# Weight stores moved from GpSimd's queue to ScalarE's in larger pieces, FFN transposes moved into the next group's first matmul, and other buffer rings

### Which function is being tuned?

```python
xn = _layernorm(x)
# attention: q, k, v = xn @ W_q, xn @ W_k, xn @ W_v; rope on q and k; causal softmax(q k^T / sqrt(D)) v @ W_o
def weight_quant(w):
    scale = 1.0 / jnp.clip(jnp.mean(jnp.abs(w)), 1e-05)
    return jnp.clip(jnp.round(w * scale), -1.0, 1.0) / scale
def bitlinear158(x, w, b):
    xq = act_quant(rms_norm(x))        # rows rounded to integers of at most 127
    wq = weight_quant(w)
    return jnp.einsum('bsd,od->bso', xq, wq) + b
h = silu(bitlinear158(xn, w1, b1))
h = gelu(h, approximate=False)
h = layer_norm(h, ln_g, ln_b)
return x + attention(xn) + bitlinear158(h, w2, b2)
```

### What was edited?

The rounded weights now go out from ScalarE's queue, two pieces at a time (256 KB), and the two buffers `O8` are twice as large. W_o is laid out in device memory so that a piece of 1 MB is one contiguous block. The last part of `pass2`, the eight units of transposes, is no longer advanced in `ffn2` but in the `ffn1` that follows, one unit every second step; for the last group it stays in `ffn2`, from step 27 on. The ring W2 has 4 buffers instead of 5, GB 4 instead of 3, BS 3 instead of 2, XR 3 instead of 4. The small tiles DT, NBM, LB, CC, SS, DQ, D2 and HS have moved. `tick` in the first stage has slightly different rates. Left out of the diff: the declarations of the small tiles and buffers that only moved.

```diff
@@ -289,14 +293,17 @@
 
         def sign(n):
             _, wi, u = units[n]
-            b = u % 2
-            t = self.sgn8(self.O8[b], self.WS[n % 4], self.nmag, d[n], sto.get(b))
-            sto[b] = self.dma(POOL, f"bo{b}",
-                              self.wq_scr[wi][u // 4][:, (u % 4) * 1024:(u % 4 + 1) * 1024],
-                              self.O8[b], t)
-            self.wq_tok[wi][u // 4].append(sto[b])
+            b = u // 2 % 2
+            t = self.sgn8(self.O8[b][:, u % 2 * 1024:(u % 2 + 1) * 1024], self.WS[n % 4], self.nmag,
+                          d[n], sto.get(b), *self.o8_w)
+            self.o8_w = ()
             self.wait(ACT, t)
             load(n + 4)
+            if u % 2:
+                sto[b] = self.dma(ACT, f"bo{b}",
+                                  self.wq_scr[wi][u // 4][:, b * 2048:(b + 1) * 2048].bitcast(U8),
+                                  self.O8[b].bitcast(U8), t)
+                self.wq_tok[wi][u // 4].append(sto[b])
             self.bg_end = [t, *sto.values()]
 
         for n in range(4):
@@ -501,12 +508,13 @@
             if s == 3:
                 next(self.bg)
             elif s > 3:
-                self.tick(1.0 if s < 64 else 2.2)
+                self.tick(1.1 if s < 64 else 2.0)
         while self.bg_n < 128:
             next(self.bg)
         self.pair_t, self.rope_t, self.ko_st, self.xn_st, self.xqt_st = pair_t, rope_t, ko_st, xn_st, xqt_st
         e = [rope_mul[93], rope_mul[94], rope_mul[95]]
         self.bank = [e[0], e[0], e[1], e[1], e[2], e[2], tp_free[0], tp_free[1]]
+        self.o8_w = (e[0],)
         st.close()
 
 
@@ -532,16 +540,13 @@
             return
         p = self.order.pop()
         dst = self.U[slot]
-        if kind == "v":
-            tok = self.dma(POOL, f"uw{slot}", dst, self.wv_in[e], *waits)
+        if kind != "x":
+            src = self.wv_in[e] if kind == "v" else self.wo_in[4 * e + q]
+            tok = self.dma(POOL, f"uw{slot}", dst, src, *waits)
         else:
-            src = self.xn_scr if kind == "x" else self.wo_in
-            src = src[4 * q:4 * q + 4, :, e * 512:(e + 1) * 512].rearrange("k p c -> p k c")
+            src = self.xn_scr[4 * q:4 * q + 4, :, e * 512:(e + 1) * 512].rearrange("k p c -> p k c")
             dst = dst.rearrange("p (k c) -> p k c", k=4)
-            if kind == "x":
-                waits = (*waits, *(self.xn_st[4 * q + z] for z in range(4)))
-            eng, sem = (SP, f"u{slot}") if kind == "x" else (POOL, f"uw{slot}")
-            tok = self.dma(eng, sem, dst, src, *waits)
+            tok = self.dma(SP, f"u{slot}", dst, src, *waits, *(self.xn_st[4 * q + z] for z in range(4)))
         self.u_at[p], self.u_ld[p] = slot, tok
 
 
@@ -704,22 +710,20 @@
         Q2T = [self.at(f"Q2T{i}", 64 * 256, BF16, R2 + 32 * KB * i) for i in range(2)]
         QB = [self.at(f"QB{i}", 2048, BF16, R2 + (64 + 4 * i) * KB) for i in range(2)]
         JK = self.at("JK", 1024, BF16, R4)
-        DQ = self.at("DQ", 16, F32, R4 + 2 * KB)
-        D2 = self.at("D2", 16, F32, R4 + 2 * KB + 64)
-        HS = [self.at(f"HS{i}", 32, F32, R4 + 2 * KB + 128 + 128 * i) for i in range(2)]
+        DQ, D2, HS = self.DQ, self.D2, self.HS
         XQ = [self.at(f"XQF{i}", D, BF16, R4 + (4 + 4 * i) * KB) for i in range(2)]
         B1 = [self.at(f"B1_{i}", 512, F32, R4 + (12 + 2 * i) * KB) for i in range(2)]
         BA = [self.at(f"BA{i}", 512, F32, R4 + 16 * KB + 2 * KB * i) for i in range(2)]
         B2 = self.at("B2", 512, F32, R4 + 16 * KB)
         XR = [self.at(f"XR{i}", 512, F32, o) for i, o in
-              enumerate((R2 + 64 * KB, R2 + 66 * KB, R4 + 12 * KB, R4 + 14 * KB))]
-        BS = [self.at(f"BS{i}", 512, F32, R2 + (68 + 2 * i) * KB) for i in range(2)]
+              enumerate((R2 + 64 * KB, R4 + 12 * KB, R4 + 14 * KB))]
+        BS = [self.at(f"BS{i}", 512, F32, R2 + (66 + 2 * i) * KB) for i in range(3)]
         W1A = [self.at(f"W1A{i}", 4096, FP8, o) for i, o in
                enumerate((R2 + 64 * KB, R2 + 68 * KB, R3 + 24 * KB, R3 + 28 * KB))]
         W1B = [self.at(f"W1B{i}", 4096, FP8, BG + 2 * KB + 4 * KB * i) for i in range(4)]
-        W2 = [self.at(f"W2_{i}", 4096, FP8, R3 + 4 * KB * i) for i in range(5)]
-        GB = [self.at(f"GB{i}", 1024, F32, R3 + (20 + 4 * i) * KB) for i in range(3)]
-        NW2 = 5
+        W2 = [self.at(f"W2_{i}", 4096, FP8, R3 + 4 * KB * i) for i in range(4)]
+        GB = [self.at(f"GB{i}", 1024, F32, R3 + (16 + 4 * i) * KB) for i in range(4)]
+        NW2 = 4
 
         f1_free = {0: self.bank[2], 1: self.bank[3]}
         tp_free = [self.bank[0], self.bank[1]]
@@ -866,7 +870,7 @@
                 u = {i: self.stt(hc[i], hc[i], HS[i % 2][:, 16:17], GB[gbuf(n)], ALU.subtract,
                                  ALU.mult, rstd_t[i], gb_ld[n]) for i in grp}
                 gb_free[gbuf(n)] = u[grp[1]]
-                nxt = 2 if g == 0 else 3
+                nxt = 2 if g == 0 else 4
                 if n + nxt < 16 or g:
                     gbload(n + nxt)
                 u = {i: self.stt(hc[i], hc[i], HS[i % 2][:, 20:21], GB[gbuf(n + 1)], ALU.mult, ALU.add,
@@ -896,8 +900,6 @@
                 s_t[i] = self.ts(hs[:, 27:28], hs[:, 26:27], hs[:, 24:25], 127.0, ALU.mult,
                                  ALU.mult, a)
             yield "normed"
-            for _ in range(2):
-                yield
             units = [(i, q) for q in range(4) for i in grp]
             qt = {}
 
@@ -911,7 +913,7 @@
                 h_free[i % 2, q] = qt[u]
             quant(0)
             quant(1)
-            yield
+            yield "ready"
             for u in range(8):
                 i, q = units[u]
                 n = nq[0] + u
@@ -930,9 +932,12 @@
                 if u < 6:
                     quant(u + 2)
                 yield
+                if g < 7:
+                    yield
             nq[0] += 8
 
         def ffn2(g, fill):
+            at = None
             for e in range(4):
                 for rz in range(8):
                     k = 32 * g + 8 * e + rz
@@ -955,7 +960,10 @@
                                                BA[n % 2], y_t[n])
                             baload(n + 2)
                     w2load(k + NW2)
-                    next(fill, None)
+                    if at != "ready" or (g == 6 and 8 * e + rz > 26):
+                        at = next(fill, None)
+                        if g == 6 and at is None:
+                            at = "ready" if 8 * e + rz > 18 else None
             q2_pe[g] = pe
 
         xload(0)
@@ -978,9 +986,9 @@
         def xrload(n, *w):
             if n < 64:
                 e, i = cells[n]
-                xr_ld[n] = self.dma(SP, f"xr{n % 4}", XR[n % 4],
-                                    self.x_in[2 * i][:, e * 512:(e + 1) * 512], xr_free.get(n - 4), *w)
-        for n in range(4):
+                xr_ld[n] = self.dma(SP, f"xr{n % 3}", XR[n % 3],
+                                    self.x_in[2 * i][:, e * 512:(e + 1) * 512], xr_free.get(n - 3), *w)
+        for n in range(3):
             xrload(n, f1_end, b1_free[15])
         gbload(0, f1_end)
         gbload(1, f1_end)
@@ -997,13 +1005,13 @@
                             self.u_ld[p], av_ev[i // 4], yp_free[bk], sig=(v == 15 or i == 15))
                 if i == 15 and v % 4 == 3:
                     self.fetch(self.u_at[p], t)
-            yp_free[bk] = self.tt(BS[n % 2], YP[bk], XR[n % 4], ALU.add, t, xr_ld[n],
-                                  b_st.get(cells[n - 2][::-1] if n > 1 else None), f1_end)
+            yp_free[bk] = self.tt(BS[n % 3], YP[bk], XR[n % 3], ALU.add, t, xr_ld[n],
+                                  b_st.get(cells[n - 3][::-1] if n > 2 else None), f1_end)
             xr_free[n] = yp_free[bk]
-            a = self.tt(BS[n % 2], BS[n % 2], B2, ALU.add, yp_free[bk], b2_ld)
-            b_st[i, e] = self.dma(SP, f"bs{n % 2}", self.base_scr[i][:, e * 512:(e + 1) * 512],
-                                  BS[n % 2], a)
-            xrload(n + 4)
+            a = self.tt(BS[n % 3], BS[n % 3], B2, ALU.add, yp_free[bk], b2_ld)
+            b_st[i, e] = self.dma(SP, f"bs{n % 3}", self.base_scr[i][:, e * 512:(e + 1) * 512],
+                                  BS[n % 3], a)
+            xrload(n + 3)
             if i == 15 and e < 3:
                 b2_ld = self.dma(SP, "b2", B2, self.b2_in[:, (e + 1) * 512:(e + 2) * 512], a)
             if n > 3 and n % 2 == 0 and not normed:
@@ -1020,13 +1028,11 @@
             b1load(n, *o_end)
         for k in range(NW2):
             w2load(k, *o_end)
-        for n in range(16, 19):
+        for n in range(16, 20):
             gbload(n, *o_end)
         for n in range(2):
             baload(n, *o_end, *self.bg_end)
-        self.qb_w = (b_st[14, 3], b_st[15, 3])
-        next(fill)
-        next(fill)
+        self.qb_w = (b_st[13, 3], b_st[14, 3], b_st[15, 3])
         next(fill)
         ffn1(1, fill)
         for _ in fill:
@@ -1034,10 +1040,10 @@
         for g in range(8):
```

(30 more changed lines are left out.)

### Where does the old version spend its time?

One profiled execution on the slowest core, in us unless ns is written; L12 is line 12 of the kernel. 1 busy time (PEld: TensorE's weight loads), 2 busy tenths in 40 slices (PEclk: granted clock), 3 DMA queues, 4 the chain that ended last, 5 costly groups with the idle time before them and its releaser, 6 DMA issues.

```text
span 4312.3 us, 50790 instructions; the slowest of 8 cores (4247.9 to 4312.3 us)
## 1 busy us (share of the span) xinstructions
PE 3626.7 (84%) x17812; PEld 1695.3 (39%) x17812; DVE 1722.3 (40%) x2335; ACT 1663.1 (39%) x2190; POOL 562.1 (13%) x820
## 2 busy tenths in 40 slices
PE   3999978986658788976655898989989898998989
PEld 2445433433324344432222444434444443444444
DVE  4557614544333100122554426262453627254350
ACT  3445523234433555445422252433425243343420
POOL 1333320011101000111111101010110101011010
PEclk9889989998888899987878999999999999999999
DMA  9989999656656897787999666675766667575565
GB/s 231 301 260 294 287 243 299 210 181 206 199 168 204 275 276 223 209 233 231 258 246 238 217 197 216 195 239 179 231 188 204 211 199 231 187 243 179 179 187 159
DMA packets 290779, 960.93 MB, mean 223 GB/s; under 512 B 34784, under 2 KB 59616, under 8 KB 283360
## 3 DMA queue, kind: packets, MB, share of 16 engines
q1 hardware_dynamic: 152544, 487.85, 35.5%
q10 hardware_dynamic: 73728, 268.47, 21.7%
q0 software_dynamic: 64256, 201.37, 17.0%
HBM read 873.66 MB, written 117.44 MB: 230 GB/s over the span
## 4 chain that ended last, share of the span: by engine, by line
PE 53%; DMA 26%; issue 8%; DVE 6%; ACT 6%; POOL 0%; ACTq 0%; another core or an unknown queue 0%; DVEq 0%; SPq 0%; POOLq 0%
PE F L122 18%; PE Y L122 16%; PE KP L122 13%; DMA w2q_scr<-O 5%; DMA WS<-w_in 5%; PE AT L122 4%; DMA TR<-tr_in 4%; DMA w1q_scr<-O 4%; DMA GB<-be_in 2%; ACT O L132 2%; DMA y<-BA 2%; PE TQ L125 1%; DVE H L151 1%; DMA base_scr<-BS 1%; DMA U<-wo_in 1%
## 5 line engine op out<-in xcount | busy, mean ns | idle before, releaser
L122 PE MATMUL Y<-W,Q2T 128*128 128x512 fp8e4 x4096 | 905.3, 382 | 0.0
L122 PE MATMUL F<-W1B,XQF 128*128 128x512 fp8e4 x3584 | 778.0, 380 | 14.0 <-DMA W1B<-w1q_scr 14.0
L122 PE MATMUL KP<-XT,WKQ 128*128 128x512 bf16 x3072 | 711.0, 395 | 50.6 <-DVE RT2a L148 40.6
L122 PEld LDWEIGHTS Y<-W,Q2T 128*128 128x128 bf16 x4096 | 401.5, 99 | 478.3 <-issue 14.6
L122 PEld LDWEIGHTS F<-W1B,XQF 128*128 128x128 bf16 x3584 | 350.8, 98 | 436.8 <-issue 17.3
L132 ACT ACTIVATE O<-WS,nmag 128x1024 fp8e4<-128x1024 f32 x256 | 293.7, 1147 | 514.5 <-DMA w2q_scr<-O 284.5
L122 PEld LDWEIGHTS KP<-XT,WKQ 128*128 128x128 bf16 x3072 | 308.0, 101 | 434.1 <-issue 154.3
L151 DVE SCALAR_TENSOR_TENSOR H<-F,DQ,B 128x512 f32<-128x512 f32 x256 | 191.7, 751 | 637.0 <-PE F L122 623.1
L128 ACT ACTIVATE JK<-H 128x1024 bf16<-128x1024 f32 x256 | 270.0, 1055 | 417.7 <-DVE H L151 402.4
L128 ACT ACTIVATE WS<-WS 128x1024 f32<-128x1024 f32 x256 | 270.5, 1057 | 270.1 <-DMA WS<-w_in 251.8
L122 PE MATMUL Y<-U,AVT 128*128 128x512 bf16 x1024 | 247.6, 405 | 132.0 <-DMA U<-wo_in 92.9
(11 more groups left out here) (100 smaller groups left out, 2740.9 us busy)
## 6 DMA issues: line engine op xcount, KB each, us to landing
WS<-w_in ACTq DMA_DIRECT2D x512, 512.0 KB, 6.7
W<-w2q_scr SPq DMA_DIRECT2D x256, 512.0 KB, 4.7
W1B<-w1q_scr SPq DMA_DIRECT2D x224, 512.0 KB, 4.1
TR<-tr_in SPq DMA_DIRECT2D x96, 512.0 KB, 12.5
XA<-x_in SPq DMA_DIRECT2D x32, 1024.0 KB, 16.6
B<-b_in POOLq DMA_DIRECT2D x128, 256.0 KB, 4.0
GB<-g_in POOLq DMA_DIRECT2D x64, 512.0 KB, 6.5
GB<-be_in POOLq DMA_DIRECT2D x64, 512.0 KB, 6.9
```

What stands on the lines that cost most here:

```text
L122: return self.put(PE, lambda e: e.matmul(out, lhsT, rhs, start=start, stop=stop), waits, sig)
```

### How long did it take before?

| what | value |
|---|---|
| median of 3 runs | 4303.2 us (4284.8 to 4480.0) |
| profiled execution | 4314.2 us, span 4312.3 us (core 0, the slowest of 4247.9 to 4312.3) |
| TensorE busy | 3626.7 us, 84% |
| VectorE, ScalarE, GpSimd busy | 1722.3, 1663.1, 562.1 us |
| DMA | 960.93 MB, mean 223 GB/s |
| Silu and Gelu on H, 128x2048 | 128 of them, 1902 ns each |
| Square on H, 128x1024 | 256 of them, 1055 ns each |
| second FFN matmul Y<-W,Q2T | 4096 of them, 905.3 us busy |
| first FFN matmul F<-W1B,XQF | 3584 of them, 778.0 us busy |

### What happened to the run time?

New time over old: 0.9546, so faster.

The changed kernel takes 0.9546 of the time of the kernel before, 95% interval 0.9454 to 0.9638: 4.5% faster. Two of its four executions took 4096.4 and 4101.9 us (the kernel before beside them: 4284.8 and 4303.2 us); in the other two, at 4326.1 and 4413.7 us, one die ran at a lower clock, as happens to either kernel, so the median over all four is 4214.0 us, and such executions and such dies are left out of the ratios and comparisons here.

What follows compares the result with a forecast made beforehand. The prediction took TensorE's work to set the end, with its idle time as the loss to recover. From 4303 us it subtracted 100 (FFN loop), 60 (scores) and 90 (first FFN matmul and W_o): about 4053 us, range 3960 to 4150.

Steps and rivals of the forecast that it cites:

- The direction: Whole kernel: faster by over 2% at chance 0.93, within 2% at 0.05, slower by over 2% at 0.02.
- the two sources: TensorE's FFN-loop wait for QB, 125.8 us, goes nearly whole; most of ScalarE's store waits, 129.2 and 284.5 us, go.
- The FFN loop: FFN loop: moving the transposes removes nearly all 125.8 us of waiting for QB, for a net gain of 100 us.
- the cost of the move: FFN loop: evictions queue behind ScalarE's burst and rounding delays F's evictions, 3 to 5 us a group, about 25 us.
- Scores: Scores stage: later buffer reuse cuts TensorE's idle time, much of it the 141.0 us wait for DT; gain 60 us.
- First FFN matmul and W_o: These two stages: contiguous W_o and larger stores lift the DMA rate, most of 92.9 us waiting could fall; gain 90 us.
- The strongest way to slower: Earlier stages stay DMA-bound; in six FFN groups two bursts delay evictions, 156 us lost for 126 won: about 4340 us.

### Why was the prediction right and wrong?

All times by stretch are medians over the 8 cores. The main cause of the measured 4.5% is twofold. Storing the rounded weights in pairs, which makes the stores larger and asks for their buffer again later, gives 83 us of 188: with this alone the kernel took 0.9720 of its time. Moving the transposes together with a fourth GB buffer (and a W2 ring of 4 instead of 5) gives 76 to 78 us: with these alone it took 0.9845. The W_o stage gives another 26 us that the stores don't explain, 15 of them from the layout of W_o on top of the stores.

**The direction and the two sources: right.** The prediction named TensorE's wait for the rounded rows QB and ScalarE's waits for its stores. The first fell from 125.8 to 1.9 us, the second from 413.7 to 168.7 us. It forecast 250 us and 188 came. Two of the four executions took 4096.4 and 4101.9 us, 43 to 49 us above the 4053 us that were forecast and inside its range of 3960 to 4150 us; the median over all four, 4214.0 us, is above it. Three terms of the sum were mis-sized, and one was missing.

**The FFN loop, 100 us forecast, 76 measured: the step that failed is the cost of the move.** The prediction set the 125.8 us of waiting for QB against 3 to 5 us of new cost in a group, 25 us in all. The loop lost about twice that. What it priced was right: ScalarE's burst of Silu, Gelu and Square holds one transpose for 4.04 us in each group, 30.2 us in all. What it put at nothing is the rest: in the changed kernel 4.2 us of waiting for the second matmul's weights, 3.8 us for F, and 6 us more of TensorE's busy time; some 6 us stay open. The cost would have been three to four times the 25 us without the ring of 4 GB buffers, which the prediction did not mention. With the transposes moved alone the loop gave only 39 us. VectorE itself was late: in one group it waited 12.3 us for a load of GB, then stood at output evictions behind loads of BA, and TensorE waited 8.3 us for F instead of 18 us for QB. Over the loop the waits for F were 32.7 us, and TensorE was busy 20 us longer. With the rings of GB and W2 changed as well, the waits for F were 6.1 us and the loop gave 77.5 us.

**Scores, 60 us forecast, 24 measured (35 with P times xn): mis-sized, and read from the wrong wait.** The prediction took the 141.0 us of waiting for DT (small diagonal tiles that VectorE makes for TensorE) as a sign of ScalarE's stores. That wait didn't fall: its median over the cores is 126.2 us in both kernels, and 141.0 was the highest of the eight. In the changed kernel's scores stage (start, us, instruction):

```profile
1187.52 0.69 DVE L155 TENSOR_REDUCE NBM<-AT 128x1 f32<-128x512 f32 x1 [5.16 <-PE AT L123]
1188.13 0.25 DVE L146 TENSOR_SCALAR DT<-ident,CC 128x128 bf16<-128x128 bf16 x1
...
1188.52 0.38 PE L123 MATMUL AT<-DT,P 128*128 128x128 bf16 x4 [1.11 <-DVE DT L146]
...
1204.49 0.58 PE L123 MATMUL AT<-DT,P 128*128 128x128 bf16 x4 [5.81 <-DVE DT L146]
```

DT stands in VectorE's order behind the row maximum of the unit that TensorE has just finished, so TensorE waits 1.11 us for it, and ScalarE has no part in that. On the slowest core 51 of the 61 waits are of this kind, under 2 us each and 59.8 us together; before it was 50 of 60, with 58.7 us. The one of 5.81 us stands behind a chain that does pass through ScalarE's Exp. But the ten longer waits together did not fall on every core: they went from 82 to 68 us on the slowest cores and from 51 to 67 us on core 4. What fell are two smaller waits of TensorE in the scores: 12.7 us behind ScalarE's roundings O and 8.2 us for ScalarE's P, both to nothing at the median core; TensorE's busy time fell by another 5 us (303.1 to 297.8).

**First FFN matmul and W_o, 90 us forecast, 58 measured: too large.** The stores alone gave 12 and 18 us there. Of TensorE's 92.9 us of waiting for W_o 64.6 stayed, where "most" was to fall. In the first FFN matmul the wait for evicted banks of F halved, from 67.5 to 36.0 us at the median core, but did not go. The DMA engines were as busy in the W_o stage as before, 0.90 and 0.91. Their rate rose, from 235 to 266 GB/s, which was the idea. The W_o stage as a whole, before and then after:

```profile
2061.00:2431.00 370.00, 236.68 (x975) 98.55 (x973) 186.80 (x263) 100.92 (x113) 50.34 (x86) 0.82 0.90 235
```

```profile
1958.00:2281.00 323.00, 229.45 (x965) 96.45 (x962) 186.57 (x263) 92.33 (x103) 13.43 (x24) 0.85 0.91 266
```

**Left out: the product with W_v.** It gave 17 us, all of which the stores alone gave too. TensorE was idle for 15 us of the 249 there before, on the slowest core; after, it was idle for 1 us of 226, and busy 9 us less at a granted clock of 0.99 instead of 0.97. That this term was missing made the miss of the sum smaller, by luck.

**The strongest way to slower did not come.** It set 156 us of evictions behind ScalarE's bursts against the 126 us won. TensorE waited for Q2T 30.3 us in all: only one unit of eight in a group meets a burst.

### What carries over to other kernels?

A wait names the place where an engine was met late, not why it was late. Before moving work away from a wait, look at what the late engine itself waited for; here that was a load of GB, and the move paid fully only when the ring for it was made deeper too. Read a wait on every core before building on it: the 141.0 us for DT were the highest of eight, and the median of 126.2 us did not move. An edit can be worth little until another is made: contiguous loads of W_o took 2 us off their stage alone and 15 us after the stores of rounded weights had been paired, though the time of the whole kernel did not show these 15 us. And who issued those stores made no difference, while pairing them in larger buffers took 83 us off; whether by their size or by the later reuse of a buffer is open.

### What did the runs show of the hardware?

- The engine that issues the stores of rounded weights made no difference of over 5 us in any stretch, although an issue took 0.54 us of GpSimd's time and about 0.46 us of ScalarE's own.
- GpSimd's issue of a W_o load took 0.77 us at the median with 2 KB runs, and 0.55 to 0.56 us with 8 KB runs and nothing else changed; this alone moved the stage by only 2 us.
- A short wait of TensorE costs more than itself. With the transposes moved alone, TensorE waited 8.34 us for F, and the next 16 matmuls took 6.49 us, where 16 take 3.62 us otherwise. The granted clock was 0.58 in those 7 us, with TensorE busy 6.92 of them, and 1.00 in the 110 us of the second matmul before it, busy throughout:

```profile
2555.00:2665.00 110.00, 110.00 (x512) 49.89 (x510) 70.03 (x85) 35.06 (x53) 13.91 (x26) 1.00 0.83 262
2682.00:2689.00 7.00, 6.92 (x27) 2.83 (x28) 1.79 (x2) 0.00 (x0) 1.07 (x2) 0.58 0.46 119
```
